# Arccosine attention: two more tiles of half angles on TensorE, the last square on VectorE, merged roots and arctangents

## The edit

- TensorE makes the half angles of tiles 0 and 1 too, so of seven tiles in 28 parts. The first five parts of a head lie in the five banks of the cosines' ring, the others in the two banks as before. The first eight are issued ahead of the next head's first cosines. VectorE's half angles and ScalarE's long logarithm of tiles 0 and 1 fall away.
- VectorE squares the last tile, behind the last signs, in place of ScalarE (from the second head on).
- The roots of pairs 0 to 5 are taken two pairs in one instruction (from the second head on), and all arctangents.

```diff
 CLIP = 1.0 - 1e-7
 POWER = -3.2
 PAIRS = NT // 2
-BY_PE = (5, 7, 9, 11, 13)
+BY_PE = (0, 1, 5, 7, 9, 11, 13)
 RING = 5
 ONE8, TWO8 = 0x38, 0x40
...
             run_of = {i: r for r, tiles in enumerate(runs) for i in tiles}
             run_after = {p: [r for r, tiles in enumerate(runs) if tiles[0] // 2 == p] for p in range(PAIRS)}
             n_runs, n_bank_parts = len(runs), len(bank_parts)
+            opening = 2 * T // BANK
             beside_clips, pair_cols = 3 * T // 2, 2 * T
             early = [(k * beside_clips, (k + 1) * beside_clips) for k in range(PAIRS)]
             by_pool = (NT - 1) * T
...
                 cleared, stacks_in = sem("cleared"), [first_in, sem("stacks_in1")]
                 c_ready, c_taken = sem("c_ready"), sem("c_taken")
                 neg_ready = sem("neg_ready")
-                squared, self_squared = sem("squared"), sem("self_squared")
+                squared, self_squared, last_squared = sem("squared"), sem("self_squared"), sem("last_squared")
                 rooted, arctaned = sem("rooted"), sem("arctaned")
                 halved, part_ready = sem("halved"), sem("part_ready")
                 logged, part_logged = sem("logged"), sem("part_logged")
...
                 def place_of(n):
                     return f[:, n // per_tile, n % per_tile * UNIT:(n % per_tile + 1) * UNIT].rearrange("p (a n) -> p a n", n=BANK)
+                def slot_of(head, k):
+                    return 2 * number(head + 1, "cosines", 0) + k
+                def part_bank(head, k):
+                    if k < RING:
+                        return psC[:, slot_of(head, k) % RING, :]
+                    return psX[(head * (n_bank_parts - RING) + k - RING) % 2][:]
                 def flat(first, last):
                     return f[:, first:last + 1, :].rearrange("p a t -> p (a t)")
...
                             i, q0 = n // per_tile, n % per_tile * UNIT
                             rows = K1 if kind == "cosines" else K2
                             for a in range(2):
-                                back = 3 - a
+                                slot = 2 * this + a
+                                since = slot - 2 * number(head, "cosines", 0)
                                 out = psC[:, bank_of(this, a), :]
-                                if this >= back:
-                                    pe.wait_ge(c_taken, this - back + 1)
+                                if head > 0 and since < RING:
+                                    pe.wait_ge(part_logged, (head - 1) * n_bank_parts + since + 1)
+                                elif slot >= RING:
+                                    pe.wait_ge(c_taken, (slot - RING) // 2 + 1)
                                 cols = ds(q0 + a * BANK, BANK)
                                 last = nc.tensor.matmul(out, ks[head % 2][0:rows, i * P:(i + 1) * P],
                                                         qs[head % 2][0:rows, cols], start=True, stop=kind == "cosines")
...
                             i, c = bank_parts[k]
                             pe.wait_ge(arctaned, head * PAIRS + i // 2 + 1)
-                            if head > 0 or k > 1:
+                            if k < RING:
+                                pe.wait_ge(c_taken, (slot_of(head, k) - RING) // 2 + 1)
+                            elif k >= RING + 2:
                                 pe.wait_ge(part_logged, head * n_bank_parts + k - 1)
-                            nc.tensor.matmul(psX[k % 2][:], per_right[:], f[:, i, c:c + BANK], start=True, stop=False)
-                            nc.tensor.matmul(psX[k % 2][:], minus_one[:], neg8[:, i, c:c + BANK], start=False,
+                            elif head > 0:
+                                pe.wait_ge(part_logged, head * n_bank_parts + k - RING - 1)
+                            nc.tensor.matmul(part_bank(head, k), per_right[:], f[:, i, c:c + BANK], start=True, stop=False)
+                            nc.tensor.matmul(part_bank(head, k), minus_one[:], neg8[:, i, c:c + BANK], start=False,
                                              stop=True).then_inc(part_ready, 1)
                         def products(head, p):
...
                             for p in range(PAIRS):
                                 numerators(h, p)
-                            for k in range(3):
+                            for k in range(opening):
                                 minus_half_angle(h, k)
                             next_cosines(0, [0, 1])
+                            for k in range(opening, opening + 3):
+                                minus_half_angle(h, k)
                             for p in range(PAIRS):
-                                minus_half_angle(h, 3 * p + 3)
+                                if p > 0:
+                                    minus_half_angle(h, opening + 3 * p + 3)
                                 products(h, p)
-                                minus_half_angle(h, 3 * p + 4)
+                                if p == 0:
+                                    minus_half_angle(h, opening + 3)
+                                minus_half_angle(h, opening + 3 * p + 4)
                                 next_cosines(p, [2])
-                                minus_half_angle(h, 3 * p + 5)
+                                minus_half_angle(h, opening + 3 * p + 5)
                                 next_cosines(p, [3])
                                 next_cosines(p + 1, [0, 1])
...
                             tiles = f[:, first:last + 1, :]
                             nc.vector.scalar_tensor_tensor(tiles, neg[:, first:last + 1, :], float(np.pi) / 2 / ONE8, tiles,
                                                            ALU.mult, ALU.subtract).then_inc(halved, 1)
+                        def square_last(head):
+                            dve.wait_ge(neg_ready, head * NT + NT)
+                            tile = f[:, NT - 1, :]
+                            nc.vector.tensor_tensor(tile, tile, tile, ALU.mult).then_inc(last_squared, 1)
                         def scale_values(head, p):
                             tiles = slice(2 * p, 2 * p + 2)
...
                             copy_sums(h)
                             if more:
                                 pair_signs(h + 1, PAIRS - 1)
+                                square_last(h + 1)
                         normalise(H - 1)
                     @block.gpsimd
...
                     @block.scalar
                     def _(act):
-                        def root_pair(head, p):
-                            pair = flat(2 * p, 2 * p + 1)
-                            rest = pair if head == 0 else f[:, NT - 1, :] if p == PAIRS - 1 else None
-                            if rest is not None:
-                                act.wait_ge(neg_ready, head * NT + 2 * p + 2)
-                                nc.scalar.activation(rest, rest, ACT.Square).then_inc(self_squared, 1)
-                                act.wait_ge(self_squared, p + 1 if head == 0 else PAIRS + head)
-                            if head > 0:
-                                act.wait_ge(squared, (head - 1) * len(squares) + squares_of[p])
-                            nc.scalar.activation(pair, pair, ACT.Abs_reciprocal_sqrt, bias=1.0, scale=-1.0).then_inc(rooted, 1)
+                        def root_pairs(head, pairs):
+                            tiles = flat(2 * pairs[0], 2 * pairs[-1] + 1)
+                            if head == 0:
+                                act.wait_ge(neg_ready, 2 * pairs[-1] + 2)
+                                nc.scalar.activation(tiles, tiles, ACT.Square).then_inc(self_squared, 1)
+                                act.wait_ge(self_squared, pairs[-1] + 1)
+                            else:
+                                act.wait_ge(squared, (head - 1) * len(squares) + squares_of[pairs[-1]])
+                                if pairs[-1] == PAIRS - 1:
+                                    act.wait_ge(last_squared, head)
+                            nc.scalar.activation(tiles, tiles, ACT.Abs_reciprocal_sqrt, bias=1.0, scale=-1.0).then_inc(rooted, len(pairs))
+                        def arctangents(head, pairs):
+                            act.wait_ge(c_taken, number(head, "numerators", (pairs[-1] + 1) * per_pair))
+                            tiles = flat(2 * pairs[0], 2 * pairs[-1] + 1)
+                            nc.scalar.activation(tiles, tiles, ACT.Arctan).then_inc(arctaned, len(pairs))
                         def log_run(head, run):
                             tiles = flat(runs[run][0], runs[run][-1])
...
                             i, c = bank_parts[k]
                             act.wait_ge(part_ready, head * n_bank_parts + k + 1)
-                            nc.scalar.activation(f[:, i, c:c + BANK], psX[k % 2][:], ACT.Ln, bias=1.0,
+                            nc.scalar.activation(f[:, i, c:c + BANK], part_bank(head, k), ACT.Ln, bias=1.0,
```

(31 more changed lines are left out.)

## The program it belongs to

```python
q = _l2norm(to_heads(q)); k = _l2norm(to_heads(k)); v = to_heads(v)      # 16 heads of 16
cos = jnp.einsum('bhsd,bhtd->bhst', q, k)                               # 2048 x 2048
g_dist = jnp.arccos(jnp.clip(cos, -1.0 + EPS, 1.0 - EPS))
attn_score = (1.0 + g_dist) ** (-3.2)
n_r = jnp.sum(attn_score, axis=-1)
n_c = jnp.sum(attn_score, axis=-2)
k_tilde = (1 / n_r)[..., :, None] * attn_score * (1 / n_c)[..., None, :]
probs = k_tilde / jnp.maximum(jnp.sum(k_tilde, axis=-1, keepdims=True), 1e-12)
out = jnp.einsum('bhst,bhtd->bhsd', probs, v)
```

## Where the time went without the edit

| what | value |
|---|---|
| time, median of 3 (lowest to highest) | 2905.93 us (2905.61 to 2911.34) |
| profiled execution: span of its slowest core (core 7) | 2941.2 us |
| the same execution: span of core 1, die 0, which the rows below show | 2900.1 us |
| busy in it, slowest core: PE, VectorE, ScalarE, GpSimd | 75%, 87%, 81%, 32% |
| mean granted TensorE clock, die 0 and die 1 | 0.859 and 0.823 |
| ScalarE's roots over a pair, each | 3.608 us |
| ScalarE's arctangents over a pair, each | 3.603 us |

### One profiled run, no edit

How to read it: one execution, slowest core, us unless ns; L and a number is a source line. 1 busy time by engine, 2 the same in 40 slices (tenths; PEclk the granted TensorE clock), 3 DMA queues, 4 the chain that set the end, 5 groups by cost and what they waited for, 6 DMA issues and landing times. The chain is left out here.

```text
span 2941.2 us, 29503 instructions; the slowest of 8 cores (2895.1 to 2941.2 us)
## 1 busy us (share of the span) xinstructions
PE 2212.1 (75%) x10276; PEld 776.8 (26%) x10276; DVE 2569.6 (87%) x3526; ACT 2371.8 (81%) x2074; POOL 940.2 (32%) x560
## 2 busy tenths in 40 slices
PE   6899998799957878667786686766667676676846
PEld 3222222445412222222222122222222222222213
DVE  5888887456679999999999999999999999999943
ACT  1576776411268999999999999999999999999991
POOL 1122223100110715336253352624427254261500
PEclk8798999788757878778778778888888888788887
DMA  2000000100110000000000000000000000000001
GB/s 85 21 17 16 15 15 10 46 1 22 43 43 11 1 11 1 11 11 0 11 1 11 11 1 11 1 11 11 1 11 1 11 5 7 11 1 0 1 1 42
DMA packets 28592, 39.68 MB, mean 13 GB/s; under 512 B 5965, under 2 KB 23501, under 8 KB 28445
## 3 DMA queue, kind: packets, MB, share of 16 engines
q1 hardware_dynamic: 28301, 37.69, 4.7%
q10 hardware_dynamic: 144, 0.10, 0.0%
HBM read 27.62 MB, written 9.96 MB: 13 GB/s over the span
## 5 line engine op out<-in xcount | busy, mean ns | idle before, releaser
L1894 POOL TENSOR_TENSOR ab_f<-ab_f 128x3072 f32<-128x3072 f32 (+2 forms) x150 | 794.7, 5307 | 1147.4 <-DVE ab_neg L1813 1147.4
L1807 DVE TENSOR_SCALAR ab_f<-ab_psC 128x1024 f32<-128x1024 f32 (+1 forms) x614 | 598.6, 1033 | 36.3 <-PE ab_psC L1725 20.6
L1823 DVE TENSOR_TENSOR ab_f<-ab_psC,ab_f 128x1024 f32<-128x1024 f32 (+1 forms) x615 | 590.7, 1033 | 4.7 <-PE ab_psC L1729 3.0
L1754 PE MATMUL ab_psX<-ab_f,ab_per_right 128*128 128x512 f32 x640 | 371.3, 664 | 292.0 <-ACT ab_f L1924 291.8
L1725 PE MATMUL ab_psC<-ab_qs,ab_ks 97*128 97x512 bf16 (+1 forms) x1024 | 413.3, 443 | 145.1 <-DVE ab_f L1807 101.9
L1725 PE MATMUL ab_psC<-X 97*128 97x512 bf16 (+1 forms) x1024 | 404.6, 434 | 121.1 <-DVE ab_f L1807 93.5
L1933 ACT ACTIVATE ab_f<-ab_f 128x2048 f32<-128x2048 f32 x256 | 491.1, 1919 | 1.0
L1910 ACT ACTIVATE ab_f<-ab_f 128x4096 f32<-128x4096 f32 x128 | 454.8, 3608 | 22.6 <-POOL ab_f L1894 21.7
L1942 ACT ACTIVATE ab_f<-ab_f 128x4096 f32<-128x4096 f32 x128 | 450.8, 3603 | 1.0 <-DVE ab_f L1823 0.8
L1729 PE MATMUL ab_psC<-ab_neg,ab_two 128*128 128x512 fp8e4 x1024 | 424.7, 415 | 0.0
L646 ACT ACTIVATE aa_pt<-aa_ps 128x512 f32<-128x512 f32 (+3 forms) x640 | 301.7, 541 | 126.4 <-PE aa_ps L673 123.9
(11 more groups left out here) (222 smaller groups left out, 2074.8 us busy)
## 6 DMA issues: line engine op xcount, KB each, us to landing
f_ew<-in_expert_w SPq DMA_DIRECT2D x4, 1024.0 KB
parts_b_q<-pb_part SPq DMA_DIRECT2D x24, 128.0 KB
parts_b_k<-pb_part SPq DMA_DIRECT2D x24, 128.0 KB
aa_q<-parts_a_q SPq DMA_DIRECT2D x31, 96.0 KB
aa_k<-parts_a_k SPq DMA_DIRECT2D x31, 96.0 KB
X<-in_x SPq DMA_DIRECT2D x4, 512.0 KB, 6.8
parts_a_q<-pa_part SPq DMA_DIRECT2D x24, 64.0 KB, 1.9
parts_a_k<-pa_part SPq DMA_DIRECT2D x24, 64.0 KB, 1.9
```

The lines of the kernel that those rows point to most:

```text
L1754: nc.tensor.matmul(psX[k % 2][:], per_right[:], f[:, i, c:c + BANK], start=True, stop=False)
L1807: last = nc.vector.tensor_scalar(place_of(n)[:, a:b, :], cosine, CLIP, -CLIP, ALU.min, ALU.max)
L1823: last = nc.vector.tensor_tensor(place_of(n)[:, a:b, :], numerator, place_of(n)[:, a:b, :], ALU.mult)
L1894: nc.gpsimd.tensor_tensor(cols, cols, cols, ALU.mult).then_inc(squared, 1)
```

## On the chip

The changed kernel took 2999.56 us (median of 4, 2977.41 to 3042.84) beside 2905.77 us for the kernel before (2904.26 to 2911.34).

The account below looks back on a forecast made before the run. A ring through VectorE, GpSimd and ScalarE in attention B was held to bound the kernel: 2.0 us saved against 5.6 or 2.6 us of waits a head, +54 or +9 us over 15 joints; forecast 2950 us, from 2896 to 2970.

Parts of the forecast that it names:

- the ring: Attention B's loop per head: VectorE's scaling to last signs, GpSimd's last squares, ScalarE's roots, arctangents, logarithms, powers; only shortening it counts.
- The two waits: ScalarE standing for the eighth and ninth half angle parts: about 2.3 and 3.3 us, 5.6 a head; 2.6 if TensorE is fast.
- TensorE's pace: TensorE's matmul speed after some 8 us idle: a half angle's main part takes 2.05 us slow, 1.02 fast; slow held likelier.
- the fast pace: Case of TensorE at full speed after its idle time: ScalarE waits about 2.6 us, net +0.6 us a head, +9 over 15 joints.
- +54 us: Forecast loss over 15 joints of heads if TensorE is slow, from +3.6 us a head; shaded for a short idle.
- The step that failed: VectorE's new square behind the last signs was claimed to lie off the ring: VectorE would only wait longer.
- The saving of 2.0 us a head: ScalarE's forecast gain in attention B: its own square and some merged starts gone, short logarithms about level; some 2.0 us.
- The sum: Net per head in attention B: some 2.0 us saved against ScalarE's new waits, +3.6 us slow or +0.6 fast.
- the slow pace: Case held likelier, TensorE slow after its idle time: ScalarE waits 5.6 us, net +3.6 us a head.
- ScalarE's square: ScalarE's squaring of the last tile, on the ring; moving it to VectorE was to save 1.89 us a head.
- the merged starts: Instruction starts ScalarE saves by merging roots and arctangents on the ring: an estimated 0.4 us a head.
- the short logarithms: On ScalarE, eight with 0.47 us a start replace one long 3.62 us one, about level; one more falls before the second pair.

## Looking back

### Why the prediction missed

The main cause of the measured loss is the wait of ScalarE for the eighth and ninth half angle part in every head, 2.17 and 2.30 us on the ring that sets a head's length (129.7 us, 124.8 before). With ScalarE's logarithms merely reordered so that little of it is left, the 15 joints of heads (from the first head's end to the last head's) took 1886.3 instead of 1937.7 us on core 1, and 1903.7 instead of 1936.3 on core 2, where TensorE was still slow at the ninth part in most heads; before the change they took 1863.9. Forecast were 2950 us, at most 2970; measured were 2999.56 as a median, and 2978.28 in the profiled execution.

- **The ring** of VectorE's clips and signs, GpSimd's last squares, ScalarE's roots to powers: right. From the second pair's scaling to the last signs a head took 52.58 us before and after. Taking two tiles of half angles off VectorE only made it wait longer: 4.97 us for the first pair's scaling.
- **The two waits**, forecast at 5.6 us a head for a slow TensorE: right in mechanism, the size was 4.47. The eighth came as reckoned (2.17 for 2.3), the ninth sooner (2.30 for 3.3), as its matmuls were back at 1.18 us behind the slow cosines.
- **TensorE's pace** after its idle time, put at some 8 us and measured at 10.87, where the trace before had 18.30: slow, 2.05 us, as held likelier. The forecast was still shaded towards the fast pace; unshaded, by its own +54 us, it would have been 2960. With TensorE kept busy over that gap the two waits fell to 2.35 us, against the 2.6 that the forecast had for the fast pace. A granted clock of 0.50 stood behind the gap, 1.00 in the same place once the gap was filled. The Trainium skill, "TensorE: Matmul & The Clock Gate", section "What's actually happening", puts it so: "the default state is throttled, and activity releases the throttle". The trace agrees.
- **The step that failed**: that VectorE's new square behind the last signs does not lie on the ring, and so costs nothing. It takes no time of VectorE's that counts, but it ran beside the first of GpSimd's three last squares and stretched that from 5.31 to 7.41 us (the three from 15.84 to 17.95), and ScalarE's last roots wait for it. With the square left out GpSimd was back at 15.84 us, and the 15 joints took 1909.7 instead of 1937.7 us. So the 1.9 us that ScalarE saved on its own square were spent at once: with the square back on ScalarE the joints took 1937.7 us, the same. The saving of 2.0 us a head in the forecast was not there: up to the first logarithm a head gained 0.15 us.
- **The sum**: forecast +3.6 us a head at the slow pace, measured 4.9: -1.9 for ScalarE's square, -0.4 for the merged starts (both as forecast), +0.6 for the short logarithms, +4.5 for the waits and +2.1 for the stretched square, which the sum had at nothing. It is luck that the miss is no larger: the waits, put 1.1 us too high, hide half of those 2.1. There was a slip in the sum as well. Its terms for ScalarE, 1.89 and 0.4 less, eight starts of 0.47 for one logarithm of 3.62, and one start more, leave a saving of 1.7 and not 2.0 us; and ScalarE's list has thirteen short logarithms ahead of the second pair's scaling where it had five, so eight more and not nine.

The Trainium skill, "SBUF — State Buffer", section "Who interferes with whom", has the rule for the stretched square: a VectorE instruction with two inputs in SBUF contends with a GpSimd instruction that reads SBUF, and the order of issue decides which of the two blocks. This trace agrees: VectorE's square began at 1619.37 and took 2.29 us, GpSimd's began 0.05 us behind it and took 2.10 us longer, while VectorE's products of a PSUM operand with an SBUF one, which ran beside the same squares before the change, left the three at 15.84 us.

What stays open: with the square left out and the logarithms reordered the joints took 1859.5 us, just 4.4 under the kernel before, and that kernel lacks a square. In this order TensorE's products of scores and values stand behind the eleventh part, and on core 2, with the logarithms alone reordered, VectorE came last in some heads; an order without that was not tried. Why TensorE's pace came back sooner on some cores than on others was not tested either.

### What to carry to other kernels

Work moved to an idle engine costs nothing only if its results are there when the busy engine reaches them: look where the last piece gets its buffer, for an early start of seven pieces is lost when the eighth and ninth must wait for a bank on the path that sets the end. Where two engines read one memory, an instruction moved off the critical engine can lengthen another engine's instruction that is on the critical path, as VectorE's square did here with GpSimd's; ask what runs beside it, not only whose time it is. And price a matmul behind a gap at the slow pace that the trace shows behind such gaps.

### What the runs showed of the hardware

- VectorE's square of 128x2048 (both operands in SBUF, 2.29 us) added 2.10 us to the one GpSimd square that ran beside it (7.41 for 5.31 us).
- After 8.83 to 13.59 idle us (second to last head, all cores, the changed kernel and its variants with this gap) TensorE made a part's main matmuls in 2.04 to 2.05 us without exception, and after 0.81 to 1.79 us, with the gap filled, in 1.09 to 1.10. When it recovered differed from head to head and core to core in one execution: with the logarithms reordered, the ninth part took 1.02 us in a head of core 1 and 1.91 in the same head of core 2; with the square left out, heads of 127.4 and 128.5 us took turns.
- Ten times the same matmul group in place of one, some 10 us of needless work a head, made the changed kernel faster: 1918.7 instead of 1937.7 us for the joints.
